# A DLRM tower on eight cores: the second unit's layer 0 with all eight whole groups in three fp32r passes

## Chip, cores and metric

The kernel runs on the eight cores of one Trainium2 chip. Each core does one eighth of the batch, with no exchange between cores. The metric is the time on the device in microseconds (us) of the slowest core.

## What is computed

The reference gathers 64 embeddings of 16 numbers for each of 512 samples, sends them through three layers of a compressed interaction network and a small dense tower:

```python
e = jnp.stack([tbl_0[ids[:, 0]], ..., tbl_63[ids[:, 63]]], axis=1)      # (512, 64, 16)
h = e
for W in (W0, W1, W2):                                                   # 64*64, 64*128, 64*128 rows, 128 columns
    h = einsum('bid,bjd,ijn->bnd', e, h, W.reshape(64, Fi, 128)); outs.append(h)
z = sum(concatenate(outs, axis=1), axis=-1)                              # (512, 384)
h = relu(concatenate([z, dense_ctx], axis=1) @ W_top1 + b_top1)
y = relu(h @ W_top2 + b_top2) @ W_top3
```

Everything is in float32. On TensorE a matmul of float32 operands costs several passes; the type fp32r, a rounded float32, costs one. A product of two float32 matrices can be written as three fp32r products: with a = a_hi + a_lo and b = b_hi + b_lo it is a_hi b_hi + a_lo b_hi + a_hi b_lo.

## The kernel before

A core has 64 samples, so 1024 columns (sample, number) in two chunks t of 512. A chunk has four sub-blocks of 128 columns.

**Layer 0** of a chunk makes h1 in one PSUM bank, `acc`, of 128 x 512. It uses that layer 0 is symmetric: pairs of fields are rolled, so that there are eight whole groups and a small last one (`GROUPS = 9`, `WHOLE = 8`). For a whole group DVE multiplies one rolled copy of the embeddings, loaded into `roll` by the DMA queue of SP, with the two copies in `xx` (`product`, L490, 128 x 1024), and PE multiplies the two halves of the product with two weight tiles of `w0` (`layer0`, `add_group`). The first chunk is done in two halves of 256 columns ("first" and unit 0), all in float32. The second chunk, unit 1, is the one that the change touches: its even groups go in float32 (two matmuls, which the profile shows as four records), its odd groups (`SPLIT`) in three fp32r passes. For these ScalarE (ACT) rounds the product into `hi` (`round_hi`, L640), DVE subtracts it from the product in place (`subtract`, L518, into `lo`), and PE does six fp32r matmuls: four with `hi`, two with `lo`. The weights are split once: ACT rounds `w0_hi` (L720), DVE subtracts `w0_lo` (L601).

**Layer 1** takes most of the time. It is cut into 128 places: eight sub-blocks s of 16 places k. At a place PE fills one of the four PSUM banks of `tps` with three fp32r matmuls (`fill_bank`, L752). Then the bank is scaled by x and summed, either by ACT into `y`, which GpSimd (POOL) adds up (`scale_bank`, L671; `add_pairs`, L434 to L440), or by DVE, which scales and adds in one instruction, four to a bank (`take_bank`, L569). The table `A_SETS` says which places are ACT's, about every second one. PE can fill the bank of place p only when that of place p - 4 is free.

After the last place of a sub-block its sums are joined into `h2t` (`finish_sub`: POOL in the first chunk, L449 and L452; DVE in the second), and PE forms g for layer 2 from it (`form_g`). Layer 2 and the tower stand at the end.

The order of the work on each engine is written out by hand: each engine walks through the places in the same order (`place`), and tables say ahead of which place of the first chunk something else is done. So unit 1's layer 0 runs between the places of the first chunk's third and fourth sub-blocks:

```python
L0_AT = tuple(38 + 5 * g // 2 for g in range(GROUPS))    # PE: 38, 40, 43, 45, 48, 50, 53, 55, 58
PROD_AT = tuple(p - 4 for p in L0_AT)                    # DVE: product
HI_AT = tuple(L0_AT[g] - 3 for g in SPLIT)               # ACT: round_hi
LO_AT = tuple(L0_AT[g] - 2 for g in SPLIT)               # DVE: subtract, ahead of a product at the same place
```

`w0_hi` is made at place 18, `w0_lo` at place 25 (`W0_HI_AT`, `W0_LO_AT`). At place 25 PE also forms g of sub-block 0 (`G_AT`), for which it waits for POOL's `h2t`. An engine takes its instructions in order: where one waits, those behind it wait too.

Of the kernel before, what the change touches and what calls it, by code (L numbers as in the profile page):

```python
# [16 lines left out]
F32 = mybir.dt.float32  # L17
F32R = mybir.dt.float32r
I32 = mybir.dt.int32
U32 = mybir.dt.uint32  # L20
ALU = mybir.AluOpType
ACT = mybir.ActivationFunctionType
# [3 lines left out]
P = 128  # L26
FIELDS, DIM, BATCH = 64, 16, 512 // CORES
NF = 128
CH = 512
SAMPLES = CH // DIM  # L30
CHUNKS = BATCH * DIM // CH
SUB = CH // P
SUB_B = P // DIM
HALF_B = SUB_B // 2
# [22 lines left out]
SUBS = CHUNKS * SUB  # L57
# [8 lines left out]
GROUPS = 9  # L66
WHOLE = GROUPS - 1
# [1 line left out]
TURNS = ((2 * WHOLE, 3 * WHOLE), (0, WHOLE))  # L69
FIRST_TURN, LAST_TURN = 3 * WHOLE, 4 * WHOLE  # L70

SPLIT = range(1, WHOLE, 2)
ROLL = 8
PROD_RING = 3
COPIES = 2 * FIELDS + LAST_TURN
# [2 lines left out]
W1_PARTS, W1_EARLY = 8, 1  # L78
# [39 lines left out]
def d_before(place):  # L118
    return place - a_before(place)
# [22 lines left out]
def build(nc, ins, out):  # L142
    with ExitStack() as ctx:
        def sb(name, shape, dt=F32):
            return ctx.enter_context(nc.sbuf_tensor(f"{name}_sb", shape, dt))

        def over(name, shape, at, dt=F32):
            return nc.alloc_sbuf_tensor_at(f"{name}_sb", shape, dt, offset=at)
# [18 lines left out]
        w1_at = here()  # L167
# [4 lines left out]
        w0_hi = sb("w0_hi", [P, len(SPLIT), 2, NF], F32R)  # L172
# [3 lines left out]
        sb("prod_space", [P, PROD_RING, 2, CH])  # L176
        prod = over("prod", [P, PROD_RING, 2, CH], prod_at)
        lo = over("lo", [P, PROD_RING, 2, CH], prod_at, F32R)
        hi = sb("hi", [P, 2, CH], F32R)
        rows = sb("rows", [P, LATE_STEPS + NEXT_STEPS, DIM])  # L180
        xa = sb("xa", [P, FIRST_STEPS * DIM])
        xturn = sb("xturn", [P, HALF_SUB, COPIES])
# [7 lines left out]
        h1_hi = sb("h1_hi", [P, CHUNKS, CH], F32R)  # L190
        h1_lo = sb("h1_lo", [P, CHUNKS, CH], F32R)
        xcol = sb("xcol", [P, CHUNKS, SUB, FIELDS])
        xdiag = sb("xdiag", [P, CHUNKS, SUB, HALF_B, FIELDS])
        y_at = here()
        y = sb("y", [P, Y_RING, CH])
        ysum = sb("ysum", [P, 2, CH])
        parts = sb("parts", [P, 2, CHAINS, NF])
        h2t = sb("h2t", [P, SUBS, NF])
        z = sb("z", [NF, 3, BATCH])

        halves = sb("halves", [P, BATCH])
# [3 lines left out]
        w0_back = over("w0_back", [P, TILES0, NF], y_at)  # L205
        w0_split = w0[:].rearrange("p (g i) n -> p g i n", i=2)[:, SPLIT.start:SPLIT.stop:SPLIT.step]
        gsum = over("gsum", [NF, FIELDS, BATCH], w1_at)
        w2 = over("w2", [P, FIELDS, NF], layer0_at)
        w1_parts = [slice(k * FIELDS * NF // W1_PARTS, (k + 1) * FIELDS * NF // W1_PARTS) for k in range(W1_PARTS)]
        top = roll[:].rearrange("p r n -> p (r n)")  # L210
# [13 lines left out]
        acc = psum("acc", [P, CH])  # L224
# [91 lines left out]
        def ring_place(unit, g, size):  # L316
            return (GROUPS * unit + g) % size
# [91 lines left out]
        @block.gpsimd  # L409
        def _(pool):  # L410
            def gather(dst, step, got):
                pool.indirect_dma_start(  # L412
                    dst, None, ins["tables"],
                    bass.IndirectOffsetOnAxis(ap=rows_of[:, step:step + 1].bitcast(U32), axis=0)).then_inc(got, 16)

            def gather_next(step):
                gather(rows[:, LATE_STEPS + step, :], FIRST_STEPS + LATE_STEPS + step, next_gathered)

            def add_pairs(t, p):

                place = t * PLACES + p
                s, k = divmod(place, KS)
                bank, banks = A_SETS[s].index(k), len(A_SETS[s])
                number = a_before(place)
                before = steps_before(s)
                if bank == 0:
                    return
                pool.wait_ge(a_done, number + 1)
                total = ysum[:, s % 2]
                if bank == 1:  # L430

                    if s > 1:
                        pool.wait_ge(h2t_ready, s - 1)
                    pool.tensor_tensor(total, y[:, (number - 1) % Y_RING], y[:, number % Y_RING], ALU.add).then_inc(y_step, 1)  # L434
                else:
                    pool.wait_ge(y_step, before + bank - 1)
                    pool.tensor_tensor(total, total, y[:, number % Y_RING], ALU.add).then_inc(y_step, 1)  # L437
                if bank == banks - 1:
                    pool.wait_ge(y_step, before + bank)
                    pool.tensor_tensor(total[:, 0:HALF], total[:, 0:HALF], total[:, HALF:CH], ALU.add).then_inc(y_step, 1)  # L440

            def finish_sub(s):

                done = steps_before(s + 1)
                if s >= FINISH_ON_V:
                    return
                pool.wait_ge(d_done, QUAD * d_before((s + 1) * KS))
                pool.wait_ge(y_step, done - 1)
                pool.tensor_tensor(ysum[:, s % 2, 0:HALF], ysum[:, s % 2, 0:HALF],  # L449
                                   parts[:, s % 2].rearrange("p u n -> p (u n)"), ALU.add).then_inc(y_step, 1)  # L450
                pool.wait_ge(y_step, done)
                pool.tensor_tensor(h2t[:, s, :], ysum[:, s % 2, 0:NF], ysum[:, s % 2, NF:2 * NF], ALU.add).then_inc(h2t_ready, 1)  # L452

            pool.memset(ones[:], 1.0).then_inc(ones_ready, 1)
            pool.wait_ge(ids_loaded, 16)
            pool.tensor_tensor(rows_of[:], ids[:, 0, :], ids[:, 1, :], ALU.add).then_inc(rows_known, 1)
            pool.wait_ge(rows_known, 1)
            for step in range(FIRST_STEPS):
                gather(xa[:, step * DIM:(step + 1) * DIM], step, first_gathered)
            for step in range(LATE_STEPS):  # L460
                gather(rows[:, step, :], FIRST_STEPS + step, late_gathered)

            for step in range(NEXT_EARLY):
                gather_next(step)

            pool.wait_ge(ident_loaded, 16)
            pool.tensor_tensor(halves[:], ident[:, 0:BATCH], ident[:, BATCH:P], ALU.add).then_inc(halves_ready, 1)

            def place(t, p):
                done = sub_at(t, p, FINISH_AT)  # L470
                if done is not None:
                    finish_sub(done)
                if t == 0:
                    if p in GATHER_AT:
                        gather_next(NEXT_EARLY + GATHER_AT.index(p))
                if is_a(t * PLACES + p):
                    add_pairs(t, p)

            each_place(place)

        @block.vector
        def _(dve):
# [31 lines left out]
            def subtract(g):  # L514

                slot = ring_place(1, g, PROD_RING)
                dve.wait_ge(hi_ready, SPLIT.index(g) + 1)
                dve.tensor_tensor(lo[:, slot], prod[:, slot], hi[:].bitcast(F32), ALU.subtract).then_inc(lo_ready, 1)  # L518

            def split_h1(t, cols, hi_done, lo_done, z1_done, count):  # L520
                first = (t * CH + cols.start) // DIM
# [106 lines left out]
        def _(act):  # L628
# [5 lines left out]
            def round_hi(g):  # L634
                act.wait_ge(prod_ready, GROUPS + g + 1)
                e = SPLIT.index(g)

                if e > 0:
                    act.wait_ge(prod_used, GROUPS + SPLIT[e - 1] + 1)
                act.activation(hi[:], prod[:, ring_place(1, g, PROD_RING)], ACT.Copy).then_inc(hi_ready, 1)  # L640

            def copy_xcol(t):
                blocks = slice(HALF_SUB if t == 0 else 0, SUB)
# [5 lines left out]
            def diagonal(t, b):  # L649

                if b == 0:
                    act.wait_ge(xcol_ready, t + 1)
                    act.wait_ge(first_xcol, 1)
                    act.wait_ge(masks_loaded, 32)
                done = act.activation(xdiag[:, t, :, b, :], xcol[:, t], ACT.Copy, scale=mask[:, b:b + 1])
                if b == HALF_B - 1:
                    done.then_inc(xdiag_ready, 1)
# [92 lines left out]
        def _(pe):  # L750
            def mm(out_, weights, moving, start=False, stop=False):
                return pe.matmul(out_, weights, moving, start=start, stop=stop, skip_group_check=True)  # L752
# [9 lines left out]
            def layer0(unit, g):  # L762

                if g == 0:
                    if unit == 0:
                        pe.wait_ge(first_z1, 1)
                    else:
                        pe.wait_ge(z1_summed, 1)
                if unit == 0 or g not in SPLIT:
                    pe.wait_ge(prod_ready, GROUPS * unit + g + 1)  # L770
                    add_group(g, ring_place(unit, g, PROD_RING), UNIT_COLS[unit], prod_used)
                    return
                e, slot = SPLIT.index(g), ring_place(unit, g, PROD_RING)
                pe.wait_ge(hi_ready, e + 1)
                if e == 0:
                    pe.wait_ge(w0_lo_ready, 1)
                for i in range(2):
                    mm(acc[:], w0_hi[:, e, i, :], hi[:, i, :])
                    mm(acc[:], w0_lo[:, e, i, :], hi[:, i, :])
                pe.wait_ge(lo_ready, e + 1)  # L780
                for i in range(2):
                    done = mm(acc[:], w0_hi[:, e, i, :], lo[:, slot, i, :])
                done.then_inc(prod_used, 1)
# [224 lines left out]
```

## Time and profile before

| | us |
|---|---|
| median of 3 runs | 197.41 (196.6 to 199.07) |
| the profiled execution | 195.47 |
| its span, slowest core (core 2) | 193.6 |
| spans of the eight cores | 188.6 to 193.6 |
| PE busy in the span of core 2 | 163.4 |
| DVE busy | 124.3 |
| POOL busy | 127.1 |
| ACT busy | 98.9 |

The span runs from the first to the last instruction of a core; the profiled execution's own time is 1.9 us longer. Times within the trace are counted from the span's start. PE is TensorE's matmul, PEld its weight load, which overlaps, DVE is VectorE, ACT ScalarE, POOL GpSimd, SP the engine that issues most DMAs. Matmuls overlap each other, so PE's cost of a piece is read from start to start and not from durations; the same holds for DVE's short instructions, which overlap by some hundredths.

### The profile page before, as it was taken

The page shows a single profiled execution, that of the slowest core. Times are in us where ns is not written, and L with a number is a line of the kernel's source. Part 1 is how long each engine was busy: PE and PEld are TensorE (multiplying, and loading weights), DVE is VectorE, ACT ScalarE, POOL GpSimd, SP SyncE. Part 2 cuts the span into 40 slices and gives each one's busy share as a digit, 9 for nine tenths or more (in the row PEclk, how much of TensorE's full clock was granted, in tenths as well). Part 3 has the DMA queues.
Part 4 walks back from the last instruction along what each step waited for, and adds up shares of the span by engine and source line. Part 5 has one row for each costly group of instructions (what it writes and reads, how often), then busy time and mean ns, then how long its engine had stood idle before and what let it go on. Part 6 is the DMA issues. An engine that isn't in the chain of part 4 may idle for free.

```text
span 193.6 us, 2625 instructions; the slowest of 8 cores (188.6 to 193.6 us)
## 1 busy us (share of the span) xinstructions
PE 163.4 (84%) x767; PEld 123.2 (64%) x767; DVE 124.3 (64%) x322; ACT 98.9 (51%) x308; POOL 127.1 (66%) x112
## 2 busy tenths in 40 slices
PE   0074798986998799999999999999898998999930
PEld 0031685855886467676676688787685785889810
DVE  0006786857896148999799488578889889830010
ACT  0205157838385246637626578777576774710200
POOL 3778878889998947972694569787588587720000
PEclk9998599999998659988899999888999999999995
DMA  5991896481006479100000599920000000000000
GB/s 102 285 263 46 220 310 154 54 219 48 2 3 59 46 239 244 56 0 0 0 2 0 161 250 300 333 120 0 3 2 2 0 0 0 0 3 3 0 0 0
DMA packets 16031, 17.08 MB, mean 88 GB/s; under 512 B 9729, under 2 KB 12354, under 8 KB 15378
## 3 DMA queue, kind: packets, MB, share of 16 engines
q1 hardware_dynamic: 14050, 14.46, 27.2%
q10 hardware_dynamic: 944, 2.20, 4.2%
q0 software_dynamic: 1024, 0.26, 1.9%
q8 instruction: 6, 0.10, 0.2%
q14 instruction: 7, 0.06, 0.1%
HBM read 16.43 MB, written 0.49 MB: 87 GB/s over the span
## 4 chain that ended last, share of the span: by engine, by line
PE 63%; DVE 10%; issue 9%; DMA 5%; POOL 5%; SPq 4%; ACT 1%
PE tps L752 43%; PE acc L752 12%; PE xx_ps L752 4%; POOL xa_sb L412 3%; DVE parts_sb L569 3%; PE g_bank L752 3%; DMA xa_sb<-tables,rows_of_sb 2%; DVE h2t_sb L546 2%; SPq L341 2%; DVE prod_sb L490 2%; DVE ysum_sb L543 2%; DMA xx_sb<-x_late 1%; PE side L752 1%; DMA ids_sb<-row_ids 1%; SPq L352 1%
## 5 line engine op out<-in xcount | busy, mean ns | idle before, releaser
L671 ACT ACTIVATE y_sb<-tps,xcol_sb 128x128 f32<-128x128 f32 x260 | 73.2, 378 | 46.2 <-PE tps L752 46.0
L437 POOL TENSOR_TENSOR ysum_sb<-ysum_sb,y_sb 128x512 f32<-128x512 f32 x49 | 64.6, 1318 | 26.5 <-ACT y_sb L671 22.8
L569 DVE SCALAR_TENSOR_TENSOR parts_sb<-tps,xcol_sb,parts_sb 128x128 f32<-128x128 f32 x236 | 66.0, 340 | 24.7 <-PE tps L752 22.3
L752 PE MATMUL tps<-w_hi_sb,h_hi_sb 128*128 128x512 f32 x128 | 57.0, 446 | 2.6 <-ACT y_sb L671 1.9
L752 PE MATMUL tps<-w_hi_sb,h_lo_sb 128*128 128x512 f32 x128 | 52.6, 411 | 0.0
L752 PE MATMUL tps<-w_lo_sb,h_hi_sb 128*128 128x512 f32 x128 | 52.6, 411 | 0.0
L752 PEld LDWEIGHTS tps<-w_hi_sb,h_hi_sb 128*128 128x128 f32 x128 | 25.6, 200 | 13.8 <-issue 7.6
L412 POOL DMA_INDIRECT rows_sb<-tables,rows_of_sb x24 | 28.2, 1175 | 6.6 <-issue 5.8
L752 PEld LDWEIGHTS tps<-w_hi_sb,h_lo_sb 128*128 128x128 f32 x128 | 25.6, 200 | 6.0 <-DVE h_lo_sb L524 0.2
L752 PEld LDWEIGHTS tps<-w_lo_sb,h_hi_sb 128*128 128x128 f32 x128 | 25.6, 200 | 5.9 <-issue 1.1
L752 PE MATMUL acc<-prod_sb,w_sb 128*128 128x256 f32 (+1 forms) x80 | 25.8, 453 | 0.2 <-DVE prod_sb L490 0.2
L752 PEld LDWEIGHTS acc<-prod_sb,w_sb 128*128 128x128 f32 x80 | 15.8, 204 | 4.9 <-issue 2.2
L684 ACT ACTIVATE w_hi_sb<-w_sb 128x1024 fp32r<-128x1024 f32 x8 | 8.5, 1058 | 12.7 <-DMA w_sb<-w_rows 12.1
L752 PE MATMUL tps<-w_back_sb,ident_sb 128*128 128x512 f32 x6 | 4.8, 963 | 10.7 <-DMA w_back_sb<-w_back 10.7
L434 POOL TENSOR_TENSOR ysum_sb<-y_sb 128x512 f32<-128x512 f32 x8 | 10.8, 1351 | 3.3 <-ACT y_sb L671 3.3
L574 DVE TENSOR_TENSOR w_sb<-w_sb,w_back_sb 128x1920 f32<-128x1920 f32 x1 | 2.2, 2157 | 16.0 <-DMA w_end_sb<-w_end 16.0
L490 DVE TENSOR_TENSOR prod_sb<-roll_sb,xx_sb 128x1024 f32<-128x1024 f32 x8 | 11.0, 1378 | 0.0
L530 DVE TENSOR_TENSOR w_lo_sb<-w_sb,w_hi_sb 128x1024 fp32r<-128x1024 f32 x8 | 9.7, 1213 | 1.2 <-ACT w_hi_sb L684 1.2
L752 PEld LDWEIGHTS tps<-w_back_sb,ident_sb 128*128 128x128 f32 x6 | 1.8, 328 | 12.8 <-issue 12.8
L412 POOL DMA_INDIRECT xa_sb<-tables,rows_of_sb x8 | 7.7, 964 | 2.4 <-issue 2.1
L623 DVE SCALAR_TENSOR_TENSOR y_sb<-acc,roll_sb 64x256 f32<-64x256 f32 x1 | 0.4, 416 | 12.5 <-PE acc L752 12.5
L440 POOL TENSOR_TENSOR ysum_sb<-ysum_sb 128x256 f32<-128x256 f32 x8 | 7.7, 956 | 0.6
(83 smaller groups left out, 155.2 us busy)
## 6 DMA issues: line engine op xcount, KB each, us to landing
w_sb<-w_rows SPq DMA_DIRECT2D x8, 512.0 KB, 6.8
w_sb<-w_rows SPq DMA_DIRECT2D x4, 1024.0 KB, 12.1
roll_sb<-x_next SPq DMA_DIRECT2D x8, 256.0 KB
w_sb<-w_tiles ACTq DMA_DIRECT2D x2, 512.0 KB
w_back_sb<-w_back ACTq DMA_DIRECT2D x1, 1024.0 KB, 8.9
roll_sb<-x_late SPq DMA_DIRECT2D x8, 128.0 KB
roll_sb<-W_top SPq DMA_DIRECT2D x1, 768.0 KB
xx_sb<-x_next SPq DMA_DIRECT2D x4, 128.0 KB
```

The costliest lines, as they stand in the source:

```text
L341: sp.dma_start(w1[:, w1_parts[k]], ins["w1_rows"][:, w1_parts[k]]).then_inc(w1_loaded[k], 16)
L412: pool.indirect_dma_start(dst, None, ins["tables"], bass.IndirectOffsetOnAxis(ap=rows_of[:, step:step + 1].bitcast(U32), axis=0)).then_inc ...
L434: pool.tensor_tensor(total, y[:, (number - 1) % Y_RING], y[:, number % Y_RING], ALU.add).then_inc(y_step, 1)
L437: pool.tensor_tensor(total, total, y[:, number % Y_RING], ALU.add).then_inc(y_step, 1)
L440: pool.tensor_tensor(total[:, 0:HALF], total[:, 0:HALF], total[:, HALF:CH], ALU.add).then_inc(y_step, 1)
L490: dve.tensor_tensor(prod[:, slot, :, cols], both, x, ALU.mult).then_inc(ready, 1)
L530: dve.tensor_tensor(w1_lo[:, w1_parts[k]], w1[:, w1_parts[k]], w1_hi[:, w1_parts[k]].bitcast(F32), ALU.subtract).then_inc(w1_lo_ready, 1)
L543: dve.tensor_tensor(ysum[:, s % 2, 0:HALF], ysum[:, s % 2, 0:HALF], parts[:, s % 2].rearrange("p u n -> p (u n)"), ALU.add).then_inc(joine ...
L569: dve.scalar_tensor_tensor(part, bank, scale, part, ALU.mult, ALU.add).then_inc(d_done, 1)
L671: done = act.activation(y[:, number % Y_RING, u * NF:(u + 1) * NF], tps[:, p % RING, u * NF:(u + 1) * NF], ACT.Copy, scale=xcol[:, t, s % ...
L684: act.activation(w1_hi[:, w1_parts[k]], w1[:, w1_parts[k]], ACT.Copy).then_inc(w1_hi_ready, 1)
L752: return pe.matmul(out_, weights, moving, start=start, stop=stop, skip_group_check=True)
```

## The change

`SPLIT` becomes all eight whole groups. So unit 1's even groups too are rounded by ACT, subtracted by DVE and multiplied in six fp32r matmuls, where they were two float32 matmuls; and `w0_hi`, `w0_lo` hold all 16 weight tiles and not eight (the two instructions become 128 x 2048). `hi` gets two buffers. To make room, `h2t` and `xdiag` lie in the space of raw W1, which is free once `w1_lo` is made; so POOL's first `finish_sub` and ACT's first `diagonal` of a chunk get a wait for that.

```diff
-SPLIT = range(1, WHOLE, 2)
+SPLIT = range(WHOLE)
+HI_RING = 2
...
-        hi = sb("hi", [P, 2, CH], F32R)
+        hi = sb("hi", [P, HI_RING, 2, CH], F32R)
...
-        xdiag = sb("xdiag", [P, CHUNKS, SUB, HALF_B, FIELDS])
...
-        h2t = sb("h2t", [P, SUBS, NF])
...
+        h2t = over("h2t", [P, SUBS, NF], w1_at + FIELDS * BATCH * 4)
+        xdiag = over("xdiag", [P, CHUNKS, SUB, HALF_B, FIELDS], w1_at + (FIELDS * BATCH + SUBS * NF) * 4)
...
             def finish_sub(s):
...
+                if s == 0:
+                    pool.wait_ge(w1_lo_ready, W1_PARTS)
...
             def subtract(g):
...
-                dve.tensor_tensor(lo[:, slot], prod[:, slot], hi[:].bitcast(F32), ALU.subtract).then_inc(lo_ready, 1)
+                dve.tensor_tensor(lo[:, slot], prod[:, slot], hi[:, g % HI_RING].bitcast(F32), ALU.subtract).then_inc(lo_ready, 1)
...
             def round_hi(g):
...
-                if e > 0:
-                    act.wait_ge(prod_used, GROUPS + SPLIT[e - 1] + 1)
-                act.activation(hi[:], prod[:, ring_place(1, g, PROD_RING)], ACT.Copy).then_inc(hi_ready, 1)
+                if e >= HI_RING:
+                    act.wait_ge(prod_used, GROUPS + SPLIT[e - HI_RING] + 1)
+                act.activation(hi[:, g % HI_RING], prod[:, ring_place(1, g, PROD_RING)], ACT.Copy).then_inc(hi_ready, 1)
...
             def diagonal(t, b):
                 if b == 0:
+                    act.wait_ge(w1_lo_ready, W1_PARTS)
...
             def layer0(unit, g):
...
-                    mm(acc[:], w0_hi[:, e, i, :], hi[:, i, :])
-                    mm(acc[:], w0_lo[:, e, i, :], hi[:, i, :])
+                    mm(acc[:], w0_hi[:, e, i, :], hi[:, g % HI_RING, i, :], start=g == 0 and i == 0)
+                    mm(acc[:], w0_lo[:, e, i, :], hi[:, g % HI_RING, i, :])
```

On DVE, from unit 1's first product on, the rows before are these (a row is a line, an operation, out<-in, and how many in a row; four `parts_sb` instructions are one bank of layer 1):

```order
L490 TENSOR_TENSOR prod_sb<-roll_sb,xx_sb 128x1024
L569 SCALAR_TENSOR_TENSOR parts_sb<-tps,xcol_sb,parts_sb 128x128 x4
L490 TENSOR_TENSOR prod_sb<-roll_sb,xx_sb 128x1024
L569 SCALAR_TENSOR_TENSOR parts_sb<-tps,xcol_sb,parts_sb 128x128 x4
L518 TENSOR_TENSOR lo_sb<-prod_sb,hi_sb 128x1024
L569 SCALAR_TENSOR_TENSOR parts_sb<-tps,xcol_sb,parts_sb 128x128 x4
L490 TENSOR_TENSOR prod_sb<-roll_sb,xx_sb 128x1024
L569 SCALAR_TENSOR_TENSOR parts_sb<-tps,xcol_sb,parts_sb 128x128 x4
```

The same piece of DVE's order in the changed kernel, whose lines are numbered four higher here:

```order
L494 TENSOR_TENSOR prod_sb<-roll_sb,xx_sb 128x1024
L573 SCALAR_TENSOR_TENSOR parts_sb<-tps,xcol_sb,parts_sb 128x128 x4
L522 TENSOR_TENSOR lo_sb<-prod_sb,hi_sb 128x1024
L494 TENSOR_TENSOR prod_sb<-roll_sb,xx_sb 128x1024
L573 SCALAR_TENSOR_TENSOR parts_sb<-tps,xcol_sb,parts_sb 128x128 x4
L522 TENSOR_TENSOR lo_sb<-prod_sb,hi_sb 128x1024
L573 SCALAR_TENSOR_TENSOR parts_sb<-tps,xcol_sb,parts_sb 128x128 x4
L494 TENSOR_TENSOR prod_sb<-roll_sb,xx_sb 128x1024
L573 SCALAR_TENSOR_TENSOR parts_sb<-tps,xcol_sb,parts_sb 128x128 x4
```

A subtraction now stands behind each product, with the four instructions of one bank between them, where it stood behind every second one.

On PE, places 37 to 40 before: the last matmul of a bank, layer 0's group 0, two banks and group 1 (`w_hi_sb`, `w_lo_sb` are the weights of `w0` where the output is `acc`, and those of W1 where it is `tps`):

```order
L752 MATMUL tps<-w_hi_sb,h_lo_sb 128x512
L752 MATMUL acc<-prod_sb,w_sb 128x512 x2
L752 MATMUL tps<-w_hi_sb,h_hi_sb 128x512
L752 MATMUL tps<-w_lo_sb,h_hi_sb 128x512
L752 MATMUL tps<-w_hi_sb,h_lo_sb 128x512
L752 MATMUL tps<-w_hi_sb,h_hi_sb 128x512
L752 MATMUL tps<-w_lo_sb,h_hi_sb 128x512
L752 MATMUL tps<-w_hi_sb,h_lo_sb 128x512
L752 MATMUL acc<-hi_sb,w_hi_sb 128x512
```

And the same place of PE's order in the changed kernel, up to the first bank behind group 0:

```order
L757 MATMUL tps<-w_hi_sb,h_lo_sb 128x512
L757 MATMUL acc<-hi_sb,w_hi_sb 128x512
L757 MATMUL acc<-hi_sb,w_lo_sb 128x512
L757 MATMUL acc<-hi_sb,w_hi_sb 128x512
L757 MATMUL acc<-hi_sb,w_lo_sb 128x512
L757 MATMUL acc<-lo_sb,w_hi_sb 128x512 x2
L757 MATMUL tps<-w_hi_sb,h_hi_sb 128x512
```

Two float32 matmuls became six fp32r ones, of which the last two wait for DVE's subtraction.

## Rows read from the trace of the kernel before

**Rows 1.** Chain that ended last, in order of time: start us, us, what.
```profile
79.14 1.61 DVE prod_sb L490
80.77 1.07 ACT hi_sb L640
...
83.45 0.81 PE acc L752 x2
...
174.05 7.14 PE xx_ps L752 x128
```

**Rows 2.** Windows: length, busy (instructions) PE, PEld, DVE, ACT, POOL, clock; cores 2, 4.
```profile
76.57:105.95 29.38, 29.32 (x107) 20.56 (x108) 27.46 (x55) 16.37 (x49) 19.80 (x15) 0.90 0.06 18
...
75.41:104.06 28.65, 28.58 (x108) 19.42 (x108) 27.57 (x55) 16.35 (x49) 21.34 (x16) 0.97 0.16 51
```

**Rows 3.** Timeline of PE on core 2: a float32 group, then a split group.
```profile
102.18 1.88 PE L752 MATMUL acc<-prod_sb,w_sb 128*128 128x512 f32 x4
...
104.13 0.39 PE L752 MATMUL tps<-w_lo_sb,h_hi_sb 128*128 128x512 f32 x1
...
105.28 0.39 PE L752 MATMUL acc<-hi_sb,w_hi_sb 128*128 128x512 f32 x1
...
106.20 0.62 PE L752 MATMUL acc<-lo_sb,w_hi_sb 128*128 128x512 f32 x2
106.66 0.40 PE L752 MATMUL tps<-w_hi_sb,h_hi_sb 128*128 128x512 f32 x1
```

**Rows 4.** Timeline of DVE on core 2: start us, us, instruction [idle before <-releaser].
```profile
80.66 1.11 DVE L569 SCALAR_TENSOR_TENSOR parts_sb<-tps,xcol_sb,parts_sb 128x128 f32<-128x128 f32 x4
81.87 1.53 DVE L518 TENSOR_TENSOR lo_sb<-prod_sb,hi_sb 128x1024 fp32r<-128x1024 f32 x1
83.32 1.11 DVE L569 SCALAR_TENSOR_TENSOR parts_sb<-tps,xcol_sb,parts_sb 128x128 f32<-128x128 f32 x4
...
97.02 1.84 DVE L518 TENSOR_TENSOR lo_sb<-prod_sb,hi_sb 128x1024 fp32r<-128x1024 f32 x1 [0.51 <-ACT hi_sb L640]
98.79 0.60 DVE L565 TENSOR_SCALAR parts_sb<-tps,xcol_sb 128x128 f32<-128x128 f32 x2
...
104.72 1.23 DVE L518 TENSOR_TENSOR lo_sb<-prod_sb,hi_sb 128x1024 fp32r<-128x1024 f32 x1
105.87 0.68 DVE L486 TENSOR_TENSOR prod_sb<-roll_sb,xx_sb 64x512 f32<-64x512 f32 x1
```

**Rows 5.** Timeline of ACT and DVE on core 2, around the split of w0.
```profile
54.38 1.07 ACT L720 ACTIVATE w_hi_sb<-w_sb 128x1024 fp32r<-128x1024 f32 x1
...
60.49 1.14 ACT L671 ACTIVATE y_sb<-tps,xcol_sb 128x128 f32<-128x128 f32 x4 [1.07 <-PE tps L752]
...
67.93 1.13 DVE L569 SCALAR_TENSOR_TENSOR parts_sb<-tps,xcol_sb,parts_sb 128x128 f32<-128x128 f32 x4 [4.08 <-PE tps L752]
```

**Rows 6.** Timeline of all engines around place 25, core 2; then core 5.
```profile
62.27 1.58 DVE L601 TENSOR_TENSOR w_lo_sb<-w_sb,w_hi_sb 128x1024 fp32r<-128x1024 f32 x1
62.84 1.32 POOL L452 TENSOR_TENSOR h2t_sb<-ysum_sb 128x128 f32<-128x128 f32 x1
...
64.22 0.43 PE L752 MATMUL side<-mask_sb,h2t_sb 128*128 128x8 f32 x2 [1.98 <-POOL h2t_sb L452]
...
59.52 1.22 DVE L601 TENSOR_TENSOR w_lo_sb<-w_sb,w_hi_sb 128x1024 fp32r<-128x1024 f32 x1
...
63.97 0.45 POOL L452 TENSOR_TENSOR h2t_sb<-ysum_sb 128x128 f32<-128x128 f32 x1
```

**Rows 7.** Windows of 4 us on core 2: columns as in rows 2, then DMA share, GB/s.
```profile
36.00:40.00 4.00, 3.33 (x15) 2.37 (x13) 3.78 (x10) 2.79 (x11) 3.09 (x4) 1.00 0.52 94
...
68.00:72.00 4.00, 4.00 (x9) 2.77 (x10) 1.63 (x6) 1.63 (x6) 1.55 (x3) 0.50 0.68 228
...
120.00:124.00 4.00, 4.00 (x19) 3.09 (x18) 2.25 (x8) 2.81 (x11) 3.71 (x4) 0.81 0.97 322
...
128.00:132.00 4.00, 4.00 (x17) 3.33 (x16) 3.10 (x12) 2.69 (x10) 3.34 (x4) 0.81 0.00 0
```

## Prediction, written before the run

> **What bounds the kernel now.** I read the chain of waits first. Over the whole span it names mostly PE, but the reader should look at the stretch that the change touches. Where unit 1's layer 0 begins, the chain runs through DVE's products, ACT's rounding and DVE's subtraction, and only then back to PE's `acc` matmuls; from there it stays mostly with PE up to layer 2 [rows 1]. So I took a window there: from the start of DVE's first product of unit 1 (76.57) to the end of its last subtraction (105.95). In these 29.38 us PE is busy 29.32 and DVE 27.46 [rows 2]. PE's busy time counts overlapping matmuls and short waits inside them, so it can't tell who leads; DVE's can. DVE has 1.92 us to spare in the whole stretch, and core 4, whose granted clock was fuller (0.97 against 0.90), has 28.65 - 27.57 = 1.1 us [rows 2]. Both engines are nearly full. The question is which one the change loads.
>
> **What it does to PE.** The two passes from 106.20 to 106.66 give 0.23 us for an fp32r pass. A float32 group begins at 102.18, and the second pass behind it at 104.13, so the group takes 104.13 - 0.23 - 102.18 = 1.72 us. A split group takes from 105.28 to 106.66, which is 1.38 us [rows 3]. The change turns four of the first into the second: 4 x 0.34 = 1.4 us less for PE at a full clock; at the 0.81 that is granted in some stretches [rows 7] I estimate 1.4 / 0.81 = 1.7 us.
>
> **What it does to DVE and ACT in that stretch.** DVE gets four more subtractions. Those of before took, from their start to that of the next instruction, 1.45 us (81.87 to 83.32), 1.77 (97.02 to 98.79) and 1.15 (104.72 to 105.87) [rows 4]. I take the middle one, so 4 x 1.45 = 5.8 us, with 4.6 and 7.1 as ends.
>
> Now each subtraction follows its product with only one bank of DVE between them. That bank covers 1.11 us (80.66 to 81.77) while ACT rounds for 1.07 and hands over; the subtraction of before that stands in this position starts at 81.87, so 0.10 us of waiting is left [rows 1, 4]. Eight of these are 0.8 us. The upper end is the 0.51 of the row at 97.02, where DVE waited longer for ACT [rows 4].
>
> DVE's idle time of 1.92 us goes: it was mostly DVE waiting for PE or for ACT, and with DVE late those are there before it. So DVE needs 27.46 + 5.8 + 0.8 = 34.1 us where the stretch had 29.38, that is 4.7 us more. I walked the new order with these numbers to see whether PE would be late for DVE anywhere. In five places PE has five banks of 3 x 0.23 and two groups of 1.38, 6.2 us; DVE has two of its eight products with all that goes with them, a quarter of 34.1, so 8.5 us. PE is ahead each time.
>
> ACT gets four more roundings of 1.07, 4.3 us on 16.37 busy of 29.38 [rows 1, 2]. It takes them in order, so an ACT bank behind a rounding waits until DVE's product is there, and PE may then stand at a full ring; that delays PE, which is early by then, and costs nothing of its own as long as DVE is the last.
>
> PE takes the last two passes of a split group when the subtraction is done. Before, the last such passes began at 106.20 in PE's own turn, 0.25 us after the subtraction's end at 105.95 [rows 2, 3]. I leave 0.2 us of this as slack, so PE is later by 4.7 - 0.2 = **4.5 us** behind group 7. Its own 1.4 to 1.7 us are gone in the waiting and are not taken off. From there the chain is PE's [rows 1], and I see nothing behind it that could give this back. The load of W2, which moves with it, is no danger: in the window at 128 us the DMA engines are already at 0.00, and layer 2 begins at 174.05 [rows 1, 7].
>
> **The split of w0.** `w0_hi` on ACT and `w0_lo` on DVE double. On ACT 1.07 us more at 54.38 lie ahead of a wait of the same 1.07 for PE at 60.49, so nothing. On DVE itself also nothing: it waits 4.08 us behind it [rows 5]. But POOL is hit. At place 25 PE waits 1.98 us for POOL's `h2t` of sub-block 0; that POOL instruction took 1.32 us on core 2, where it ran beside `w0_lo` (62.27 to 63.85) and ended just behind it, and 0.45 us on core 5, where `w0_lo` was long over [rows 6]. So POOL stands while DVE's instruction holds something that it needs. I estimate the second half of a double `w0_lo` at 1.1 us, somewhat under the 1.22 that a whole one of 128 x 1024 took on core 5. POOL's `h2t`, and PE behind it, would come **1.1 us** later; the ends are 0, if the slowest core is one where PE isn't waiting for POOL here, and 1.6, the whole of core 2's row.
>
> The Trainium skill's page SBUF — State Buffer, section Who interferes with whom, says that a VectorE instruction with two SBUF inputs and a GpSimd instruction that reads SBUF exclude each other, and that the loser is blocked, not slowed. By that rule the whole 1.1 us is lost, as core 2's rows suggest; if the two merely shared bandwidth, it would be about half, 0.55, and the total 5.05 instead of 5.6.
>
> The two new waits for `w1_lo` cost nothing: `w1_lo` is complete at place 6, and the waits stand at place 16 and later. The second buffer of `hi` only takes a wait away from ACT. The moved tensors change no instruction.
>
> **The sum.** 4.5 + 1.1 = 5.6 us, so a span of 193.6 + 5.6 = 199.2 and, with the 1.9 us around it, 201.1 against the profiled execution's 195.47. The runs' median is 197.41, and on that basis I forecast 197.4 + 5.6 = **203.0 us**, 2.8% more. What a measurement of this kernel can tell from no change is about 2%, here 3.95 us, so up to 201.4.
>
> From the ends: subtractions of 1.15 and no POOL term give 4.5 - 1.2 = 3.3, so 200.7; subtractions of 1.77 and 1.6 for POOL give 4.5 + 1.3 + 1.6 = 7.4, so 204.8.
>
> **The rivals.**
> *PE leads, and the subtractions hide.* Then the time falls by PE's 1.4 to 1.7 us, to about 195.9. For it: the chain names PE from 83 us on [rows 1]. Against it: DVE has 1.9 us free and gets 6.6. It decides while DVE's 27.46 plus what is added stays below the stretch's length, which would need subtractions of about 0.3 us; 1.15 is the shortest seen.
>
> *The clock gives it back.* On core 2 the granted clock is 0.81 in the windows at 120 and 128 us [rows 7], neither of the two levels of 1.2 and 2.4 GHz. A PE that waits in the layer 0 stretch may be granted a full clock behind it. If these 12 us ran at 1.0, 12 x 0.19 = 2.3 us come back: 5.6 - 2.3 = 3.3, so 200.7, inside 2%. For it: core 4's higher clock [rows 2] shows that the grant differs from core to core. Against it: behind layer 0 PE is as dense as before.
>
> *ACT's queue becomes the brake.* If each rounding is late as at 97.02, each of the eight waits is 0.51 and not 0.10: 8 x 0.41 = 3.3 us on top, 8.9 in all, 206.3. For it: ACT takes its banks in the same queue, and PE's lateness makes them come late. Against it: ACT is busy only 56% of the stretch, and DVE's lateness gives it time.
>
> That PE's waits pull the clock to 1.2 GHz, as at 68 us where 0.50 was granted after a wait of 2 us [rows 6, 7], I hold for unlikely: the new waits are about 1 us each, and the window at 36 us, with PE busy 3.33 of 4, kept 1.00 [rows 7].
>
> **How the numbers follow.** My forecast has 0.60, PE leading 0.08, the clock 0.20, ACT's queue 0.12. Of the forecast's 0.60 some 0.05 lies below 201.4. Slower by over 2%: 0.55 + 0.12 = 0.67. Within 2%: 0.05 + 0.20 + 0.06 = 0.31, the last from PE leading, whose other 0.02 I give to faster by over 2%. The range goes from 199.5, a microsecond below the clock rival's 200.7, since the runs of before scatter by more than that, to 206.0, almost all of ACT's rival; that leaves out PE leading and some of either end, under 2 in 10.
>
> **What would show it.** In the changed profile DVE should be busy nearly without a gap from its first product to its last subtraction, over some 34 us, and PE should wait for `lo` at most groups; the groups on PE should still take 1.4 us without the waits. `w0_lo` should take 2.2 us or more, and PE's wait for POOL's `h2t` at place 25 should grow by 1. Wrong would be: a stretch below 32 us, DVE idle for more than 2 us in it, PE waiting for ACT rather than for DVE, or a clock behind 120 us that differs.

## The result, and the profile after

| | before | after |
|---|---|---|
| time of the runs, us | 197.33 (196.6 to 199.07, 4 runs) | 207.1 (205.72 to 209.5, 4 runs) |
| ratio | | 1.048 (1.042 to 1.054): slower |
| profiled execution, its span, us | 195.47, 193.6 | 207.76, 205.9 |
| first product of unit 1, mean of the cores | 74.80 | 77.45 |
| from there to the end of the last subtraction | 28.96 | 36.10 |
| from there to the issue of the result's DMA | 80.41 | 80.39 |

The last three lines are read from DVE's and SP's timelines of the eight cores of each profiled execution: +2.65, +7.14 and 0.0 make 9.8 us in the mean of the cores, as much as the times of the runs differ. In this pair nothing behind the stretch gave anything back. That part scatters by itself, though: it was 78.84 us in the profile of m1 below and 79.46 in a second profile of the changed kernel. In the experiments below most executions had some cores at a lower granted clock (near 0.82), which lengthens all that runs on them; so I compare the stretch on cores at a full clock, and the mean span of the cores with a clock of 0.90 or more, with its standard error, and give times of undisturbed executions alone.

The chain of waits of the changed kernel's slowest core (core 7), answering to [rows 1]; in the stretch it runs through products and roundings in turn, up to the last subtraction:

```profile
89.28 2.34 DVE prod_sb L494
...
91.65 1.07 ACT hi_sb L644
...
111.76 1.24 DVE lo_sb L522
...
113.04 0.73 PE acc L757 x2
```

The page of the changed kernel (core 7 too), of the costliest groups (busy us, mean ns | idle before, releaser):

```profile
L644 ACT ACTIVATE hi_sb<-prod_sb 128x1024 fp32r<-128x1024 f32 x8 | 8.5, 1059 | 15.9 <-DVE prod_sb L494 15.9
L494 DVE TENSOR_TENSOR prod_sb<-roll_sb,xx_sb 128x1024 f32<-128x1024 f32 x8 | 15.2, 1904 | 0.0
...
L522 DVE TENSOR_TENSOR lo_sb<-prod_sb,hi_sb 128x1024 fp32r<-128x1024 f32 x8 | 10.0, 1251 | 0.7
```

And the products on the page of the kernel before (core 2):

```profile
L490 DVE TENSOR_TENSOR prod_sb<-roll_sb,xx_sb 128x1024 f32<-128x1024 f32 x8 | 11.0, 1378 | 0.0
```

The reader is to see two things. A subtraction takes 1251 ns; before, three of the four took 1.53, 1.84 and 1.23 us on core 2 [rows 4] and the one at 89.16 took 1.45, which is 1512 ns in the mean. And the eight products, which the change does not touch, take 1904 ns where they took 1378: 4.2 us more.

The stretch as a window on cores 2 and 4, with the columns of [rows 2]:

```profile
76.88:113.01 36.13, 30.35 (x116) 20.15 (x116) 35.43 (x59) 19.98 (x53) 21.01 (x16) 0.97 0.06 22
```

```profile
77.83:113.97 36.14, 29.72 (x116) 19.59 (x116) 35.44 (x59) 20.02 (x53) 21.02 (x16) 1.00 0.02 6
```

DVE is busy for all but 0.7 us of it. Now DVE's timeline on core 2, answering to [rows 4]:

```profile
88.20 1.23 DVE L522 TENSOR_TENSOR lo_sb<-prod_sb,hi_sb 128x1024 fp32r<-128x1024 f32 x1
89.34 2.33 DVE L494 TENSOR_TENSOR prod_sb<-roll_sb,xx_sb 128x1024 f32<-128x1024 f32 x1
91.59 1.11 DVE L573 SCALAR_TENSOR_TENSOR parts_sb<-tps,xcol_sb,parts_sb 128x128 f32<-128x128 f32 x4
92.79 1.23 DVE L522 TENSOR_TENSOR lo_sb<-prod_sb,hi_sb 128x1024 fp32r<-128x1024 f32 x1
93.93 0.60 DVE L539 COPY gsum_sb<-side 128x256 f32<-128x256 f32 x1
94.37 2.24 DVE L494 TENSOR_TENSOR prod_sb<-roll_sb,xx_sb 128x1024 f32<-128x1024 f32 x1
```

POOL's timeline in the same stretch:

```profile
89.30 1.28 POOL L438 TENSOR_TENSOR ysum_sb<-ysum_sb,y_sb 128x512 f32<-128x512 f32 x1 [1.08 <-ACT y_sb L676]
94.24 1.29 POOL L438 TENSOR_TENSOR ysum_sb<-ysum_sb,y_sb 128x512 f32<-128x512 f32 x1 [3.65 <-ACT y_sb L676]
98.81 3.51 POOL L438 TENSOR_TENSOR ysum_sb<-ysum_sb,y_sb 128x512 f32<-128x512 f32 x2 [3.28 <-ACT y_sb L676]
```

And ACT's:

```profile
91.70 1.06 ACT L644 ACTIVATE hi_sb<-prod_sb 128x1024 fp32r<-128x1024 f32 x1 [2.48 <-DVE prod_sb L494]
92.67 0.61 ACT L685 ACTIVATE gsum_sb<-g_bank 128x256 f32<-128x256 f32 x1
93.06 1.10 ACT L676 ACTIVATE y_sb<-tps,xcol_sb 128x128 f32<-128x128 f32 x4
```

Read them together. A product ends at 91.6. ACT, which waited for it, rounds (91.70) and then takes the bank that stands behind the rounding in its queue (93.06 to 94.16). That bank releases POOL's add at 94.24. DVE meanwhile did a bank, the subtraction and a copy of g, and comes to its next product at 94.37, 0.13 us behind POOL's add. The product is over at 96.61, 1.08 us behind the add's end at 95.53, so most of the add lies inside it as waiting. The two ways from one product to the next, rounding and bank on ACT, bank and subtraction on DVE, are nearly equally long, so this comes back in half of the groups: products 4, 5, 6 and 8 take 2.33, 2.24, 2.31 and 2.31 us on core 2, the others 1.28 to 1.66. Before, an add of the same kind lay beside a bank, and the product behind it took 1.27 us; POOL's row on core 2, then DVE's:

```profile
91.94 1.40 POOL L437 TENSOR_TENSOR ysum_sb<-ysum_sb,y_sb 128x512 f32<-128x512 f32 x1 [2.40 <-ACT y_sb L671]
```

```profile
92.12 1.11 DVE L569 SCALAR_TENSOR_TENSOR parts_sb<-tps,xcol_sb,parts_sb 128x128 f32<-128x128 f32 x4
93.15 1.27 DVE L490 TENSOR_TENSOR prod_sb<-roll_sb,xx_sb 128x1024 f32<-128x1024 f32 x1
```

What PE waited for in that window on core 2 (us in total, times, longest):

```profile
PEld acc L757 <- ACT hi_sb L644: 8.0, 6, 1.6
...
PEld acc L757 <- DVE lo_sb L522: 3.4, 7, 0.6
```

Place 25 on core 2, all engines, answering to [rows 6]:

```profile
60.80 2.40 DVE L605 TENSOR_TENSOR w_lo_sb<-w_sb,w_hi_sb 128x2048 fp32r<-128x2048 f32 x1
61.13 2.65 POOL L441 TENSOR_TENSOR ysum_sb<-ysum_sb 128x256 f32<-128x256 f32 x1
...
65.63 0.60 PE L757 MATMUL side<-mask_sb,h2t_sb 128*128 128x8 f32 x2 [4.86 <-POOL h2t_sb L456]
```

POOL's fold of 128x256, 0.73 us on cores where it runs alone, takes 2.65 beside the doubled `w0_lo`, and PE waits 4.86 us where it waited 1.98. Not every core shows this: on cores 4 and 5 PE had waited 5.37 and 5.17 us before as well.

### The profile page after: what moved, and what is told of

Same layout as the page of the kernel before. It is cut to its first block, busy times and chain, and to the rows that moved or that the text cites. A ratio compares the mean times of both kernels' runs of the same rounds, so it can differ in the third digit from the quotient of the medians.

```text
span 205.9 us, 2653 instructions; the slowest of 8 cores (199.6 to 205.9 us)
## 1 busy us (share of the span) xinstructions
PE 163.0 (79%) x775; PEld 121.7 (59%) x775; DVE 134.8 (65%) x326; ACT 103.6 (50%) x312; POOL 128.8 (63%) x112
## 4 chain that ended last, share of the span: by engine, by line
PE 50%; DVE 21%; issue 7%; DMA 6%; ACT 4%; another core or an unknown queue 3%; ACTq 1%; DVEq 0%
PE tps L757 34%; DVE prod_sb L494 9%; PE acc L757 9%; DMA w_end_sb<-w_end 6%; ACT hi_sb L644 4%; PE xx_ps L757 4%; DVE parts_sb L573 3%; PE g_bank L757 2%; DVE h2t_sb L550 2%; DVE w_lo_sb L534 2%; DVE ysum_sb L547 1%; DVE w_sb L578 1%; PE side L757 1%; DVE parts_sb L569 1%
## 5 line engine op out<-in xcount | busy, mean ns | idle before, releaser
L438 POOL TENSOR_TENSOR ysum_sb<-ysum_sb,y_sb 128x512 f32<-128x512 f32 x49 | 66.0, 1346 | 32.4 <-ACT y_sb L676 29.0
L757 PE MATMUL tps<-w_hi_sb,h_hi_sb 128*128 128x512 f32 x128 | 55.0, 429 | 6.6 <-DVE parts_sb L573 3.5
L757 PE MATMUL tps<-w_hi_sb,h_lo_sb 128*128 128x512 f32 x128 | 51.9, 406 | 0.0
L757 PE MATMUL acc<-prod_sb,w_sb 128*128 128x256 f32 x64 | 17.8, 409 | 0.2 <-DVE prod_sb L494 0.2
L644 ACT ACTIVATE hi_sb<-prod_sb 128x1024 fp32r<-128x1024 f32 x8 | 8.5, 1059 | 15.9 <-DVE prod_sb L494 15.9
L494 DVE TENSOR_TENSOR prod_sb<-roll_sb,xx_sb 128x1024 f32<-128x1024 f32 x8 | 15.2, 1904 | 0.0
L757 PEld LDWEIGHTS acc<-prod_sb,w_sb 128*128 128x128 f32 x64 | 12.7, 207 | 2.5 <-DVE prod_sb L494 0.6
L757 PE MATMUL acc<-hi_sb,w_hi_sb 128*128 128x512 f32 x16 | 7.0, 440 | 5.8 <-ACT hi_sb L644 5.6
L522 DVE TENSOR_TENSOR lo_sb<-prod_sb,hi_sb 128x1024 fp32r<-128x1024 f32 x8 | 10.0, 1251 | 0.7
L569 DVE TENSOR_SCALAR parts_sb<-tps,xcol_sb 128x128 f32<-128x128 f32 x16 | 4.9, 345 | 8.0 <-remote 6.8
```

The lines of the kernel that those rows point to most:

```text
L494: dve.tensor_tensor(prod[:, slot, :, cols], both, x, ALU.mult).then_inc(ready, 1)
L522: dve.tensor_tensor(lo[:, slot], prod[:, slot], hi[:, g % HI_RING].bitcast(F32), ALU.subtract).then_inc(lo_ready, 1)
L569: dve.tensor_scalar(part, bank, scale, None, ALU.mult).then_inc(d_done, 1)
L644: act.activation(hi[:, g % HI_RING], prod[:, ring_place(1, g, PROD_RING)], ACT.Copy).then_inc(hi_ready, 1)
```

## The experiments

**Theory 1**: the products are long because POOL's adds stand in their way. **Theory 2**: they are long for another reason, and POOL only happens to run then. **Theory 3**: the later start is the doubled `w0_lo` at place 25. The edits are against the changed kernel unless another is named.

### POOL's adds cut to one column (e2_short_adds)

Part of the sums over pairs of fields is left out here; the first add of a sub-block is cut in the same way.

```diff
+                cut = slice(0, 1 if HI_AT[0] <= place <= L0_AT[-1] else CH)
...
-                    pool.tensor_tensor(total, total, y[:, number % Y_RING], ALU.add).then_inc(y_step, 1)
+                    pool.tensor_tensor(total[:, cut], total[:, cut], y[:, number % Y_RING, cut], ALU.add).then_inc(y_step, 1)
```

> The changed kernel with POOL's adds at places 35 to 58 of the first unit cut to one column of 512 (so part of the sums over pairs of fields is left out there); all waits stay. Theory 1: with nothing of length on POOL the products take 1.25 to 1.30 us each, the small one 0.6, and the stretch is 36.1 less 8 x (1.90 - 1.28) less 1.1, some 30.0 us: the four extra subtractions alone would then have cost about 1 us against the 29.0 before; time 200 to 202. Theory 2: products stay near 1.9, the stretch near 36 us.

From the third on all products took 1.21 to 1.23 us on every core. The window of the stretch on core 4:

```profile
76.69:108.65 31.96, 29.53 (x116) 19.57 (x116) 31.23 (x59) 20.18 (x53) 10.84 (x16) 1.00 0.06 19
```

36.14 became 31.96: theory 2 falls. My 30.0 was too low because I took off 1.1 us for the last small product, which lies behind the stretch's end; without that error it is 31.1. POOL's folds were not cut, and one subtraction beside them still takes 1.80 us. The one time is 201.78 us, the mean span 195.9 ± 0.7. POOL's and DVE's timelines on core 4 show the exclusion itself:

```profile
85.52 0.19 POOL L439 TENSOR_TENSOR ysum_sb<-ysum_sb,y_sb 128x1 f32<-128x1 f32 x1 [0.83 <-ACT y_sb L677]
89.09 1.26 POOL L439 TENSOR_TENSOR ysum_sb<-ysum_sb,y_sb 128x1 f32<-128x1 f32 x1 [3.37 <-ACT y_sb L677]
```

```profile
89.08 1.22 DVE L495 TENSOR_TENSOR prod_sb<-roll_sb,xx_sb 128x1024 f32<-128x1024 f32 x1
```

One column takes 0.19 us, and 1.26 where it starts 0.01 us behind a product: here POOL is the one that waits, for as long as the product runs.

### The same with four groups (m1_moves_alone, m3_four_short_adds)

m1 is the changed kernel with `SPLIT = range(1, WHOLE, 2)` and the ring indexed by `SPLIT.index(g) % HI_RING`: the ring of `hi`, the moved tensors and the new waits alone. m3 is m1 with the cut adds.

> Four groups in three passes as before, but with the ring of two hi tiles, h2t and xdiag in the space of raw W1, and the two new waits. The prediction put these at nothing: 197 to 198 us, stretch 29.0, first product at 74.8 us in the mean of the cores. Rival: the new places or the waits cost something: over 199 us, with the first product or the stretch over 1 us later or longer.

> The moves alone (four groups in three passes) with POOL's adds at places 35 to 58 cut to one column (part of the sums over pairs of fields is left out there). Products fall from 1.39 to about 1.24, subtractions from 1.50 to 1.25 us, so DVE's busy time in the stretch from 27.3 to 25.2. If DVE set the pace of the kernel before, the stretch falls from 28.2 to about 26.2, and the four extra subtractions cost 32.0 - 26.2 = 5.8 us without POOL. If PE did (it was busy in 28.0 of 28.2 us), the stretch stays at 27.5 to 28.2, and the four extra subtractions cost 4 us once POOL is out of the way: then over 3 of the 7.1 us that the stretch gained are POOL's.

m1 took 196.92 and 197.51 us, mean span 191.3 ± 0.5 against 191.6 ± 0.4 of the kernel before beside it: the moves cost nothing that can be seen. The windows of the stretch on core 4, m1 and then m3:

```profile
77.62:105.82 28.20, 28.02 (x108) 18.90 (x108) 27.31 (x55) 16.46 (x49) 21.30 (x16) 1.00 0.03 10
```

```profile
75.03:101.85 26.82, 26.82 (x106) 18.84 (x107) 25.82 (x55) 16.17 (x48) 9.19 (x15) 1.00 0.15 51
```

m3 took 196.81 us, mean span 190.9 ± 0.7. DVE's busy time fell by 1.5 us (2.1 expected) and the stretch by 1.38, nearer to the case in which DVE leads, but with PE busy throughout. (On core 4 the stretch of the changed order repeats between executions: 36.14, 36.09 in e3 and 36.01 in after_timed, both below. Single cores of after_timed lie between 35.5 and 37.1, with a mean of 36.18.) So there are four corners:

| stretch, core 4, us | adds whole | adds of one column | POOL's part |
|---|---|---|---|
| four groups | 28.20 | 26.82 | 1.4 |
| eight groups | 36.14 | 31.96 | 4.2 |
| difference | 7.9 | 5.1 | 2.8 |

Four subtractions with their waits cost 5.1 us: DVE is busy for 5.4 more (25.82 to 31.23) and idle for 0.3 less. As PE was busy in all of m3's 26.82 us, it may have kept that stretch from being shorter, and the subtractions from showing more. Another 2.8 are adds that stand in DVE's way more often than before.

### The adds kept, but sent at other times (e1_pool_gated, e5_gated_each)

```diff
                 pool.wait_ge(a_done, number + 1)
+                if next_product(place):
+                    pool.wait_ge(prod_ready, next_product(place))
...
```

`next_product` gives the product behind the last rounding at or ahead of the place.

> The changed kernel, but POOL's add of a bank that ACT took behind hi(g) also waits for the end of product g+1, so it can't start just ahead of that product. Theory 1 (POOL's add and the product, both with two inputs from SBUF, hold each other up, and the order product, bank, subtraction puts an add ahead of every product): the 8 products fall from 1.90 to about 1.35 us in the mean, the last small one from 1.77 to under 1.0, some subtractions rise to 1.3 to 1.5 because the add now reaches into them, and the stretch from the first product to the last subtraction falls from 36.1 to 32 to 33.5 us; time 203 to 205. Theory 2 (the products are long for another reason, such as the rolled tiles arriving in SBUF or ACT's rounding, and POOL only happens to run then): products stay at 1.9, the stretch at 36 us, time 207.

Products 1.65, 1.47, 1.21, 2.30, 1.22, 1.21, 1.27, 1.47 on core 2, subtractions 1.36 to 1.43, stretch 33.88 us; 33.5 to 35.0 over the cores (on three of them an add caught a subtraction, which took 2.33 or 2.34 us). The mean span is 198.7 ± 0.8. It is the right direction and 0.4 us beyond the expected end, because two adds behind one product still reach into the next (the 2.30). e5 gives each add a product or a subtraction of its own and moves `w0_lo` to place 30.

```diff
+BEHIND_PROD = {35: 1, 39: 2, 41: 3, 43: 4, 45: 5, 51: 7, 53: 8}
+BEHIND_LO = {37: 1, 46: 5}
...
-W0_HI_AT, W0_LO_AT = 18, 25
+W0_HI_AT, W0_LO_AT = 18, 30
```

> The changed kernel with each of POOL's adds between the first product and the last sent behind a product or a subtraction of its own that a bank of DVE follows, so that no two adds run one behind the other into a product; and w0_lo at place 30 instead of 25. Theory 1 (the shared access to SBUF): no product over 1.5 us from the third on, subtractions 1.2 to 1.4, stretch 32.0 (as with the short adds) to 33.0 us, so 3 to 4 us less than the changed kernel's 36.1 and 1 less than with the first gate; with the start about 1 us earlier the time is 201 to 203. If something other than POOL's adds paces the stretch, it stays at 33.5 or more.

Stretch 33.4 us on every core, 0.4 beyond what was expected; 204.12 and 205.19 us, mean span 198.1 ± 0.5, so 3.0 under the changed kernel's 201.1 ± 0.5. On core 2, DVE and then POOL:

```profile
89.17 1.11 DVE L581 SCALAR_TENSOR_TENSOR parts_sb<-tps,xcol_sb,parts_sb 128x128 f32<-128x128 f32 x4
90.37 1.38 DVE L530 TENSOR_TENSOR lo_sb<-prod_sb,hi_sb 128x1024 fp32r<-128x1024 f32 x1
```

```profile
89.38 1.29 POOL L446 TENSOR_TENSOR ysum_sb<-ysum_sb,y_sb 128x512 f32<-128x512 f32 x1 [2.35 <-DVE prod_sb L502]
```

Beside a bank, which reads `tps` from PSUM and only `parts` as a whole tile from SBUF, neither is slowed (1.11 and 1.29). The add is longer than the bank and starts 0.2 us later, so it ends 0.3 us inside the subtraction, which takes 1.38 instead of 1.23. That is why 32.0 isn't reached. No product is at 2.3 any more, though two took 1.55, over the 1.5 that I had set.

### ACT's bank ahead of the rounding (e4_bank_before_hi)

```diff
-HI_AT = tuple(L0_AT[g] - 3 for g in SPLIT)
+HI_AT = (36, 38, 42, 44, 46, 50, 52, 54)
```

> The changed kernel with ACT's order turned: the bank that stood behind each hi is taken ahead of it. Theory 1: POOL's add then comes free some 0.6 us behind the end of a product, mostly under DVE's bank, and not 2.4 us behind it, at the start of the next product: products 1.3 to 1.7 us in the mean, a wait of DVE for hi of 0.3 to 0.6 us per group, stretch 33 to 35 us instead of 36.1. Theory 2 (POOL only happens to run then): products stay at 1.9 us and the waits for hi come on top, stretch 38 us or more.

Theory 1 had the products right (1.21 to 1.28 us in five of eight on core 2, mean 1.55) and the stretch badly wrong: 44.25 us on core 2, not 33 to 35. Its DVE and then ACT:

```profile
94.21 1.11 DVE L573 SCALAR_TENSOR_TENSOR parts_sb<-tps,xcol_sb,parts_sb 128x128 f32<-128x128 f32 x4
96.86 1.45 DVE L522 TENSOR_TENSOR lo_sb<-prod_sb,hi_sb 128x1024 fp32r<-128x1024 f32 x1 [1.53 <-ACT hi_sb L644]
```

```profile
94.74 1.14 ACT L676 ACTIVATE y_sb<-tps,xcol_sb 128x128 f32<-128x128 f32 x4 [2.55 <-PE tps L757]
95.75 1.07 ACT L644 ACTIVATE hi_sb<-prod_sb 128x1024 fp32r<-128x1024 f32 x1
```

The bank that ACT now takes first is filled by PE only behind the group before, which waits for that group's subtraction. So each subtraction hangs on the one before it through PE, ACT's bank and the rounding, and DVE waits 1.1 to 2.1 us for `hi` in six of eight groups, much more than the 0.3 to 0.6 that I expected; the mean span is 209.6 ± 0.8.

### The start (m2_moves_and_split, m2_split_timed, e3_w0_lo_later, after_timed)

m2 is m1 with all 16 tiles of W0 split, though four groups use them: the doubled split alone.

```diff
-        w0_lo = sb("w0_lo", [P, len(SPLIT), 2, NF], F32R)
+        w0_lo = sb("w0_lo", [P, WHOLE, 2, NF], F32R)
...
```

> As the one with the moves alone, and W0's 16 tiles all split in hi and lo (w0_hi and w0_lo of twice the length), though only the four odd groups use them. Theory 3 (the longer w0_lo at place 25 delays POOL's h2t of the first sub and PE behind it): the first product starts 1.1 (as predicted) to 2.6 us (as seen) later than in the run with the moves alone, w0_lo takes 2.2 us or more, the stretch stays at 29 us, time 198.5 to 200.5. Rival (the later start has another cause, such as the longer stretch itself or differences between executions): the start moves by under 0.5 us, time 197 to 198.

Its mean span, 192.4 ± 0.7 against 191.6 ± 0.4, tells too little. So it was timed in more rounds, on one chip with the changed kernel and the one before.

> The kernel with the moves and W0's 16 tiles all split, four groups in three passes, timed in more rounds because of the first product's place: with theory 3 (the doubled w0_lo costs about 1 us ahead of the stretch) the mean span of the undisturbed cores is 0.7 to 1.5 us above that of the kernel before beside it; with the rival (nothing) it is within 0.4 us of it, and with the size that the two profiled executions showed it is 2 us or more above.

> The changed kernel again, on the same chip as the others, for the sum: stretch 36.1 us, time 207 us, the mean span of the undisturbed cores 9 to 10 us above that of the kernel before, of which 7 to 8 are the stretch's and 1 the doubled split's.

Mean spans: before 191.75 ± 0.37 (76 spans of cores), m2 192.82 ± 0.54, the changed kernel 200.91 ± 0.53. The doubled split costs 1.07 ± 0.65 us, the four further groups 8.1 ± 0.8 (the stretch on core 4 went from 28.23 to 36.01, so 7.8). The sum is 9.2 ± 0.7. The start of the first product says the same: on cores with a clock of 0.90 or more it lies at 74.8 to 76.9 us in the five profiles of kernels with the short split (mean 76.1) and at 76.8 to 79.1 in the nine with the doubled one (mean 77.6), so 1.5 ± 0.4 later. Of times there is one of each: 193.95 before, 199.47 for m2 and 204.8 after.

e3 is the changed kernel with `w0_lo` at place 30 and nothing else.

> The changed kernel with w0_lo at place 30 instead of 25 and nothing else. If the longer w0_lo at place 25 holds up POOL's h2t of the first sub and PE behind it (theory 3): POOL's fold takes 0.73 us on all cores, PE's wait for h2t falls from some 5 us to 3 to 4, and the first product comes about 1 us earlier, 76 to 77 us in the mean instead of 77.5; the stretch stays at 36 us; time 205.5 to 206.5. If DVE's 2.3 us count wherever they stand ahead of the first product: the start stays at 77 to 78 us, time 206.5 to 207.5.

On core 4, where the fold took 0.72 us in the changed kernel as well, PE waits 6.49 us for `h2t` where it had waited 6.39:

```profile
61.09 0.72 POOL L441 TENSOR_TENSOR ysum_sb<-ysum_sb 128x256 f32<-128x256 f32 x1
...
63.66 0.60 PE L757 MATMUL side<-mask_sb,h2t_sb 128*128 128x8 f32 x2 [6.49 <-POOL h2t_sb L456]
```

The fold took 0.72 to 0.74 us on all eight cores, where it had been held for 2.65 to 2.89 on four of the changed kernel's eight, and PE's `g` matmuls began 1.8 us earlier in the mean (64.2 against 66.0). Yet the first product came at 77.5 as in the changed kernel, with 201.2 ± 0.7 as the mean span. So keeping `w0_lo` clear of POOL shows no gain. That its 2.3 us then lie on DVE itself just ahead of the product fits this, but was only argued.

### Towards a better kernel (m4_four_gated, m5_two_groups)

m4 is m1 with the waits of e5. m5 is the kernel before with `SPLIT = range(3, WHOLE, 4)`, two groups in three passes.

> Four groups in three passes (the moves alone), with each of POOL's adds in the stretch sent behind a product or subtraction of its own that a bank of DVE follows. If POOL's adds are what lengthens DVE's work in the kernel before too: products 1.39 to 1.25, subtractions 1.50 to 1.38 us, stretch from 28.2 to 27.0 to 27.6 us (the floor of 26.8 is that of the run with the short adds, where PE was busy throughout), time 1 us under the kernel before, about the least that can be told. If the waits cost POOL more than they give DVE: stretch over 28.2 us.

> The kernel before with only groups 3 and 7 in three passes, the step in the other direction. DVE loses two subtractions of 1.5 us (3 us less in the stretch), PE gains 2 x 0.34 us of matmuls. If DVE alone set the pace of the kernel before, the stretch falls by 2 to 3 us, to 26 us, and the time to 194 to 195.5. If PE was at its limit beside it (26.8 us busy of 26.8 with the short adds), the stretch comes out at 27.5 to 28.5 us and the time within 1 us of the kernel before: four groups were where the two engines balance.

m4 missed: stretch 28.2 to 28.7 us, products mostly 1.55 and not 1.25, since with four groups a product and not a subtraction follows most banks and takes the end of the add. 196.43 and 198.87 us, mean span 192.4 ± 0.5. m5's window on core 4:

```profile
74.14:101.46 27.32, 27.32 (x102) 18.19 (x103) 24.71 (x53) 14.25 (x46) 19.04 (x15) 1.00 0.13 45
```

DVE has 2.6 us less to do than in m1, the stretch is only 0.9 shorter, and PE is busy throughout. Its one time, 194.59, stands beside 193.95 of the kernel before; the mean span of 190.6 ± 0.4 is 1.2 ± 0.5 under it. That hints at a gain of half a per cent, which the times can't tell. No kernel here is clearly better than the one before.

## Why the prediction was wrong

It had the sign and the place right, and was 4.1 us short: 207.1 against 203.0, outside its range.

- **The step that failed** is "DVE needs 27.46 + 5.8 + 0.8 = 34.1 us": 27.46 carried the eight products at their old price. On core 2 they went from 11.0 to 15.2 us. In the same sum the four subtractions were too dear (5.8; the eight of now less the four of before, 10.03 - 6.05 = 4.0, measured), and the waits about right (0.8; 0.7 idle measured). So 34.1 + 4.2 - 1.8 - 0.1 = 36.4, where 36.13 was measured. The rest of that stretch's miss is the base: 29.38 was the longest of the eight, 0.4 over their mean, and the 0.2 of slack did not show.
- **The exclusion was applied in one place only.** The prediction let POOL and DVE exclude each other at place 25 and not in the stretch, although POOL was busy 19.80 of 29.38 us there [rows 2]. Moving an instruction with two inputs from SBUF in between changes who comes first each time. Here the runs agree with the Trainium skill, SBUF — State Buffer, Who interferes with whom: it says that the order of issue decides who is blocked, and that a VectorE instruction with at most one SBUF input, outside its two-port modes, stays out of it. The one column of 1.26 us behind a product, the product of 2.24 behind an add, and the bank of 1.11 beside an add of 1.29 are the three cases. The recorded starts do not settle the order at hundredths: on core 1 of the changed kernel a fold recorded 0.02 us ahead of `w0_lo` took 2.89 us.
- **Four subtractions, 4.7 us more**: with POOL out of the way 5.1. The number came near by two errors that offset each other: 5.4 of busy time against 5.8, and 0.3 of idle time gone against 1.1 (1.9 less the 0.8 of waits).
- **ACT's queue** was the nearest rival, but not in the way it was told: DVE's waits for `hi` stayed at 0.1 us. It is ACT's bank behind the rounding that sets when POOL's add comes, and so when it collides; e1 and e5 changed in the stretch only that moment, and took 2.3 and 2.7 us off it. "PE waiting for ACT rather than for DVE" did occur (8.0 against 3.4 us on core 2), but ACT itself had waited 15.9 us for the products.
- **The split of w0, 1.1 us**: 1.07 ± 0.65 measured. The two profiled executions differ by 2.65 in the first product; the rest is scatter as far as can be told: the kernel before began earliest of the five profiles with the short split, and m1, which has it too, at 76.9, 2.1 later. How `w0_lo` costs it was told wrongly or in part. In the changed kernel POOL's fold was held on four cores of eight; on three of the others it came behind `w0_lo` and took 0.72 us, and PE's `g` began no earlier there (65.2 to 66.3 us, against 65.3 to 65.8). And e3 took the collision away and gained nothing. The way the cost takes stays open.
- **Costs put at nothing** for the ring, the moved tensors and the waits: shown by m1.
- **PE's saving hidden, the clock giving nothing back**: 80.41 and 80.39 us behind the stretch show no gain, and the granted clock of core 2 was 0.99 in the window at 120 us, where it had been 0.81, and 0.81 again at 124 and 128 us. With the scatter of that part by 1.6 us a small gain isn't excluded, but 9.2 in all against 1.07 and the stretch's 7.8 leaves little room for one.

## What to carry to other kernels

Where an instruction with two inputs from SBUF is added on VectorE, price its neighbours again as well: look which GpSimd instructions run in that stretch, what releases each, and whether it will now come just ahead of a VectorE instruction that needs the same access. Equal ways through two queues keep such a meeting in step, so it happened in four of eight groups here and not now and then. Before work is moved from one engine to another, look whether both are full: here PE's 1.4 us could not be seen while DVE got 8.0 us more to do in the stretch (27.46 to 35.43 on core 2).

## What the hardware showed that I had not expected

A start of POOL's add 0.04 to 0.13 us ahead of DVE's product cost the product 1.0 to 1.1 us, nearly the whole add of 1.28, and a product 0.01 us ahead cost an add of one column as much (1.26 instead of 0.19). The doubled `w0_lo` of 2.28 to 2.48 us held a fold of 0.73 for 2.65 to 2.89 on four cores.
